# Who evicts f in the last stage: one engine, or two with half each

## The chip, the cores and the metric

The kernel runs on one core of one Trainium2 chip. The metric is device time in microseconds for one launch. Before the change three runs gave 9518.5 to 9523.6 us, median 9521.05.

## The reference, cut to what matters

The input x is 16 images of 32 channels, 256 x 256, float32. Four layers follow each other, each `x = x + layer(group_norm(x))`: a spectral convolution, four directional scans with a 1x1 convolution, a depthwise 3x3 convolution with computed kernels, and a gated attention. Only the last concerns us:

```
xb      = x in 2x2 blocks
gate    = sigmoid((max(xb) + mean(xb)) * mlp_w + 2 * mlp_b)
cat     = concat([xb * gate, x], channels)              # 64 channels
f       = conv1x1(cat) + conv_b                         # 32 channels
cm, ca  = max over channels of f, mean over channels of f
att     = conv7x7(concat([cm, ca])) + convout_b         # 32 channels
result  = sigmoid(att) * f,  added to x
```

All of it is computed in float32.

## The kernel before, in words

The last stage is `gate_attention_phase`. An image is cut into 4 quarters of 64 rows, which lie on the four groups of 32 partitions, and each quarter into 8 slabs of 8 rows. One slab of all four quarters is one unit of work `n`; there are 128 of them. Each engine runs its own program, a loop over steps `r`, and in a step it does one piece of work for several units at different lags: `at(1)` is unit `r - 1`, `at(-2)` is unit `r + 2`. Semaphores alone join the engines. For SP, POOL, ScalarE (ACT) and VectorE (DVE) 16 steps are written out, then a loop of 24 steps runs four times, then the rest is written out; TensorE (PE) has a loop of two steps.

The work on a unit, in its order:

- SP loads x into `x_in` (L1505); ACT normalises it into `xn` (L1656, `normalise`).
- DVE pools it (`pool`: `rmax` L1714, `rsum` L1715, L1720 to L1727), ACT makes the gate (L1663, `open_gate`), DVE multiplies (`product`, L1736).
- PE mixes xn and the product into four banks of PSUM, `ps` (`mix`, L1568).
- ACT evicts `ps` with a bias into `fresh`, a ring of two (L1673, semaphore `f_ready`), and copies `fresh` into `f`, a ring of twelve (L1681, `f_kept`).
- PE transposes `fresh` in two halves (`turn`, L1581) and takes the channel mean (`mean_of`, L1591); DVE takes the channel maximum of each half (`maximum`, L1745); PE turns it back (`turn_back`, L1600); ACT evicts both maps (`ca`, L1688); SP stores them to the map in HBM (`save`, L1523).
- Some ten steps later SP fetches rows of the map (`fetch_rows`, L1516), PE convolves them into the same four banks `ps` (`conv`, L1614), ACT evicts with a sigmoid into `a` (L1696, `att`), DVE multiplies `a` with the kept `f` into `o` (`apply`, L1753), and POOL adds `o` to the output with an accumulating DMA (L1548).

So `ps` serves mix and conv in turn: mix waits for the sigmoid of the conv before it, and conv waits until f of the mix before it has left. The order within a step is written by hand, by `step` of each engine. PE: mix of `r - 1`, turn half 0 and mean of `r - 2`, turn_back of `r - 3`, conv of `r - 11`, turn half 1 of `r - 2`. ACT: f of `r - 1` out of `ps`, xn of `r + 1`, copy of f, maps of `r - 3`, gate of `r + 1`, sigmoid of `r - 11`. DVE: apply, maximum half 0, pool, product, maximum half 1. SP: rows, load of `r + 2` (which waits for xn of `r + 1`), save of `r - 3`. For the first slab of an image the rows are fetched at the end of SP's step, after a wait for all stores of that image's map.

Of the kernel before, what the change touches and what calls it, by code (L numbers as in the profile page):

```python
# [8 lines left out]
ALU = mybir.AluOpType  # L9
ACT = mybir.ActivationFunctionType  # L10
# [1383 lines left out]
def gate_attention_phase(nc, top, NB, x3, io, t, norm, maps):  # L1394
# [19 lines left out]
    with Phase(nc) as mem:  # L1414
# [4 lines left out]
        f, fresh = sb("f", [P, FR, Q, 512]), sb("fresh", [P, 2, Q, 512])  # L1419
# [7 lines left out]
        bias_f, bias_a = sb("bias_f", [P, 1]), sb("bias_a", [P, 1])  # L1427
# [3 lines left out]
        sem = lambda n: phase_sem(nc, mem, ("ga_" + n))  # L1431
# [2 lines left out]
        r_full, y_out = ([sem(f"{n}{i}") for i in range(2)] for n in ("r_full", "y_out"))  # L1434
        ca_out = [sem(f"ca_out{i}") for i in range(2)]
        coef_ready, xn_ready, pooled, sig, gated = sem("coef_ready"), sem("xn_ready"), sem("pooled"), sem("sig"), sem("gated")
        mixed, f_ready, f_kept, turned, maxed, ca_ready = sem("mixed"), sem("f_ready"), sem("f_kept"), sem("turned"), sem("maxed"), sem("ca_ready")
        mapped, conved, att, scaled = sem("mapped"), sem("conved"), sem("att"), sem("scaled")
        flat = lambda v: v.rearrange("p q n -> p (q n)")
        natural = lambda v, b, k, j: bass.AP(v.tensor, b * (C * HW) + (k * RA + 2 * j) * W, [[HW, C], [QR * W, Q], [1, 512]])  # L1440
# [48 lines left out]
        with nc.Block() as block:  # L1489
# [65 lines left out]
            @block.tensor  # L1555
            def _(pe):
                pe.wait_ge(small, 16 * 17)
                pe.wait_ge(zeroed, 3)

                def mix(n):  # L1560
                    pe.wait_ge(gated, n.count())
                    if n.after(11):
                        pe.wait_ge(att, n.count(11))
                    pe.sem_inc(passed, 1)
                    for i, src in ((1, xn[:, n.r % XR, :]), (0, prod[:, :])):
                        for j in range(4):
                            for q in range(Q):
                                last = nc.tensor.matmul(ps[C * j:C * j + C, q, :], w_mix[C * q:C * q + C, i, :],  # L1568
                                                        src[C * q:C * q + C, 512 * j:512 * j + 512],
                                                        start=(i == 1), stop=(i == 0), tile_position=(C * q, C * j))  # L1570
                    last.then_inc(mixed, 1)

                def turn(n, half):
                    if half == 0:
                        pe.wait_ge(f_ready, n.count())
                    if n.after(1) or half:
                        pe.wait_ge(maxed, n.count(1) * 2 + half)
                    for q in range(Q):
                        for r in range(2):
                            c = r * W + half * P  # L1580
                            last = nc.tensor.transpose(psT[:, q, r, :], fresh[:, n.r % 2, q, c:c + P], t["ident"][:, :])  # L1581
                    last.then_inc(turned, 1)

                def mean_of(n):

                    if n.after(2):
                        pe.wait_ge(ca_ready, n.count(2))
                    pe.sem_inc(passed, 1)
                    for q in range(Q):
                        for r in range(2):  # L1590
                            nc.tensor.matmul(psM[C * q:C * q + C, n.r % 2, 1, :], mean_w[:, r, :], fresh[:, n.r % 2, q, r * W:r * W + W],  # L1591
                                             start=(r == 0), stop=(r == 1), tile_position=(0, C * q))

                def turn_back(n):

                    pe.wait_ge(maxed, n.count() * 2)
                    pe.sem_inc(passed, 1)
                    for half in range(2):
                        for q in range(Q):
                            last = nc.tensor.matmul(psM[C * q:C * q + RA, n.r % 2, 0, half * P:half * P + P], cmT[:, n.r % 2, half, q, :], t["ident"][:, :],  # L1600
                                                    start=True, stop=True, tile_position=(0, C * q))
                    last.then_inc(mapped, 1)

                def conv(m, n):
                    if n.live:
                        pe.wait_ge(f_ready, n.count())
                    pe.wait_ge(r_full[m.r % 2], m.uses(2) * 64 + 64)
                    if not n.live and m.after(1):
                        pe.wait_ge(att, m.count(1))
                    pe.sem_inc(passed, 1)  # L1610
                    for d in range(DXS):
                        for j in range(4):
                            for q in range(Q):
                                last = nc.tensor.matmul(ps[C * j:C * j + C, q, :].rearrange("p (r w) -> p r w", w=W), w_att[C * q:C * q + C, d, :],  # L1614
                                                        rows[C * q:C * q + C, m.r % 2, 2 * j:2 * j + 2, d:d + W], start=(d == 0), stop=(d == DXS - 1),
                                                        tile_position=(C * q, C * j))
                    last.then_inc(conved, 1)

                def step(at):
                    if at(1).live:  # L1620
                        mix(at(1))
                    if at(2).live:
                        turn(at(2), 0)
                        mean_of(at(2))
                    if at(3).live:
                        turn_back(at(3))
                    if at(11).live:
                        conv(at(11), at(1))
                    if at(2).live:
                        turn(at(2), 1)  # L1630

                def outer(r):
                    step(lambda lag: At(None, r - lag))

                for r in range(PE_LEAD):
                    outer(r)
                with pe.Fori(0, PE_LOOPS) as two:
                    for e in range(2):
                        step(lambda lag, e=e: Near(two * 2, PE_LEAD + e - lag))
                for r in range(PE_LEAD + PE_LOOPS * 2, TOTAL + ATT + 1):  # L1640
                    outer(r)

            @block.scalar
            def _(act):
# [21 lines left out]
                def step(at):  # L1666
                    n = at(1)
                    if n.live:
                        act.wait_ge(mixed, n.count())
                        if n.after(2):  # L1670
                            act.wait_ge(turned, n.count(2) * 2)
                            act.wait_ge(f_kept, n.count(2))
                        act.activation(flat(fresh[:, n.r % 2, :, :]), flat(ps[:, :, :]), ACT.Identity, bias=bias_f[:, 0:1]).then_inc(f_ready, 1)  # L1673
                    if at(-1).live:
                        normalise(at(-1))
                    n = at(1)
                    if n.live:
                        act.wait_ge(f_ready, n.count())
                        if n.after(FR):
                            act.wait_ge(scaled, n.count(FR))  # L1680
                        act.activation(flat(f[:, n.r % FR, :, :]), flat(fresh[:, n.r % 2, :, :]), ACT.Copy).then_inc(f_kept, 1)  # L1681
                    n = at(3)
                    if n.live:
                        s = n.r % 2
                        act.wait_ge(mapped, n.count())
                        if n.after(2):
                            act.wait_ge(ca_out[s], n.uses(2) * 64)
                        act.activation(ca[:, s, :, :], psM[:, s, :, :], ACT.Copy).then_inc(ca_ready, 1)  # L1688
                    if at(-1).live:
                        open_gate(at(-1))  # L1690
                    m = at(11)
                    if m.live:
                        act.wait_ge(conved, m.count())
                        if m.after(1):
                            act.wait_ge(scaled, m.count(1))
                        act.activation(flat(a[:, :, :]), flat(ps[:, :, :]), ACT.Sigmoid, bias=bias_a[:, 0:1]).then_inc(att, 1)  # L1696
# [6 lines left out]
            def _(dve):  # L1703
# [35 lines left out]
                def maximum(n, half):  # L1739
# [5 lines left out]
                        last = dve.tensor_reduce(out[:, :, r, :], psT[:, :, r, :].rearrange("p q (j c) -> p q j c", c=C), AX.X, ALU.max)  # L1745
                    last.then_inc(maxed, 1)

                def apply(m):
                    dve.wait_ge(att, m.count())
                    dve.wait_ge(f_kept, m.count())  # L1750
                    if m.after(2):
                        dve.wait_ge(y_out[m.r % 2], m.uses(2) * 64)
                    dve.tensor_tensor(flat(o[:, m.r % 2, :, :]), flat(a[:, :, :]), flat(f[:, m.r % FR, :, :]), ALU.mult).then_inc(scaled, 1)  # L1753

                def step(at):
# [7 lines left out]
                        product(at(1))  # L1763
                    if at(3).live:
                        maximum(at(3), 1)

                steps(dve, step)


# [114 lines left out]
```

## Time and profile before

| | us |
|---|---|
| median of three runs | 9521.05 |
| the profiled execution, its own time | 9517.94 |
| its span, first to last instruction | 9516.3 |
| PE busy in the span | 7683.6 (81%) |
| DVE busy | 7301.7 (77%) |
| ACT busy | 4190.1 (44%) |
| POOL busy | 1028.3 (11%) |

The busy times are of the whole kernel. Its stages have different limits, so the shares say little about any one of them. The stage of the change is the last; its first instructions run at about 7340 us. The mean clock granted to TensorE was 0.921 of its full speed. What is said of a stage is read from the chain of waits (the work that ended last, followed back from the end) and from the timeline (instructions of each engine in order of time).

### The profile page before, as it was taken

How to read it: one execution, taken by the hardware profiler on the slowest of the kernel's cores; microseconds unless marked ns; L12 is line 12 of the kernel's file. 1: busy time of each engine (PE TensorE's matmuls, PEld its weight loads, DVE VectorE, ACT ScalarE, POOL GpSimd, SP SyncE). 2: the span in 40 equal slices, each digit the busy share in tenths (PEclk: the TensorE clock that was granted, in tenths of full speed). 3: DMA queues.
4: the chain of work that ended last, by engine and by line, in shares of the span. 5: the costliest groups of instructions: out<-in, count | busy, mean ns of one | idle time of the engine just before them, and what ended most of it. 6: DMA issues, size and time to landing. Idle time of an engine off the chain costs nothing. (4 is left out here: it accounts for less than half of the span.)

```text
span 9516.3 us, 265417 instructions
## 1 busy us (share of the span) xinstructions
PE 7683.6 (81%) x115142; PEld 3936.5 (41%) x115142; DVE 7301.7 (77%) x6469; ACT 4190.1 (44%) x2982; POOL 1028.3 (11%) x1557
## 2 busy tenths in 40 slices
PE   8968885888888888666599789979987588888987
PEld 4553332333333333222244445434455355555554
DVE  7647776999999999799688588768833577777773
ACT  4410001444444444344366466646621455555553
POOL 0001110000000000011011111111100022222222
PEclk9979997999999999888799899989989899999999
DMA  9769996797887978677599799889978588999998
GB/s 324 251 176 349 350 337 164 214 236 223 214 234 209 242 222 218 187 197 198 142 276 274 203 264 276 238 222 274 272 173 204 99 164 167 170 171 170 171 169 132
DMA packets 1445059, 2087.96 MB, mean 219 GB/s; under 512 B 720966, under 2 KB 1091084, under 8 KB 1366924
## 3 DMA queue, kind: packets, MB, share of 16 engines
q1 hardware_dynamic: 1227404, 1534.59, 61.6%
q0 software_dynamic: 165632, 512.34, 21.4%
q10 hardware_dynamic: 51712, 37.76, 1.4%
q14 instruction: 223, 1.83, 0.1%
q8 instruction: 88, 1.44, 0.1%
HBM read 1390.67 MB, written 693.64 MB: 219 GB/s over the span
## 5 line engine op out<-in xcount | busy, mean ns | idle before, releaser
L700 PE MATMUL ve_ps<-ve_S,held_w_dir 128*128 128x512 f32 x2048 | 1146.0, 643 | 496.4 <-DVE ve_S L686 490.1
L1052 DVE TENSOR_TENSOR_SCAN sd_S<-sd_gate,sd_xn 128x2048 f32<-128x2048 f32 x256 | 1131.7, 4421 | 355.4 <-PE sd_ps L1118 314.7
L1165 PE MATMUL sd_ps_d<-sd_tile,sd_diag 32*32 32x512 f32 x27648 | 987.2, 612 | 267.3 <-ACT sd_ps_d L1017 152.0
L675 DVE TENSOR_TENSOR_SCAN ve_S<-ve_gate,ve_xn 128x1024 f32<-128x1024 f32 x512 | 1145.3, 2279 | 72.8 <-DMA ve_gate<-gates 46.6
L681 DVE TENSOR_TENSOR_SCAN ve_M<-ve_gate,ve_S 128x1024 f32<-128x1024 f32 x512 | 1145.2, 2278 | 2.8 <-DVE ve_S L678 2.8
L1056 DVE TENSOR_TENSOR_SCAN sd_M<-sd_gate,sd_S 128x2048 f32<-128x2048 f32 x256 | 1132.7, 4425 | 8.8
L1614 PE MATMUL ga_ps<-ga_rows,ga_w_att 32*32 32x512 f32 x28672 | 1022.5, 620 | 120.8 <-DMA ga_rows<-maps 88.5
L701 PE MATMUL ve_ps<-ve_M,held_w_neg 128*128 128x512 f32 x2048 | 1113.5, 627 | 0.0
L784 ACT ACTIVATE ve_img<-ve_ps 128x1024 f32<-128x1024 f32 x256 | 491.9, 1922 | 1328.6 <-PE ve_ps L701 1328.6
L700 PEld LDWEIGHTS ve_ps<-ve_S,held_w_dir 128*128 128x128 f32 x2048 | 393.2, 202 | 1115.5 <-issue 606.9
L1165 PEld LDWEIGHTS sd_ps_d<-sd_tile,sd_diag 32*32 32x32 f32 x27648 | 504.2, 104 | 724.3 <-issue 570.7
L1614 PEld LDWEIGHTS ga_ps<-ga_rows,ga_w_att 32*32 32x32 f32 x28672 | 576.3, 105 | 487.0 <-issue 301.7
L950 POOL DMA_DIRECT2D x<-sd_x x512 | 251.4, 506 | 3972.3 <-ACT sd_x L991 3935.8
L1548 POOL DMA_DIRECT2D y<-ga_o x512 | 445.8, 1253 | 2095.4 <-DVE ga_o L1753 2023.2
L701 PEld LDWEIGHTS ve_ps<-ve_M,held_w_neg 128*128 128x128 f32 x2048 | 413.1, 202 | 535.8 <-issue 535.8
L597 PE MATMUL iv_psI<-iv_fw,iv_Z 128*128 128x512 f32 x1024 | 546.6, 684 | 101.2 <-DVE iv_xin L641 88.5
L795 ACT ACTIVATE ve_xn<-ve_img,ve_coef 128x1024 f32<-128x1024 f32 x256 | 554.7, 2167 | 87.3 <-DMA ve_img<-x 40.7
L1745 DVE TENSOR_REDUCE ga_cmT<-ga_psT 128x16 f32<-128x512 f32 x512 | 329.7, 686 | 340.1 <-PE ga_psT L1581 338.9
L1152 PE MATMUL sd_ps<-sd_x_in,keep_ident 128*128 (+1 forms) x1024 | 510.9, 645 | 0.0
L1118 PE MATMUL sd_ps<-sd_S,sd_w_pos 32*32 32x512 f32 x8192 | 428.0, 615 | 79.1 <-DVE sd_S L1058 69.9
L1118 PE MATMUL sd_ps<-sd_M,sd_w_neg 32*32 32x512 f32 x8192 | 484.6, 628 | 0.0
L991 ACT ACTIVATE sd_x<-sd_ps 128x2048 f32<-128x2048 f32 x128 | 240.6, 1880 | 499.7 <-PE sd_ps L1152 499.7
(191 smaller groups left out, 10353.4 us busy)
## 6 DMA issues: line engine op xcount, KB each, us to landing
ve_gate<-gates SPq DMA_DIRECT2D x518, 512.0 KB, 5.5
sp_xin<-x SPq DMA_DIRECT2D x128, 1024.0 KB
iv_xin<-x SPq DMA_DIRECT2D x128, 1024.0 KB, 15.4
x<-iv_xin POOLq DMA_DIRECT2D x128, 1024.0 KB, 8.7
ve_img<-x SPq DMA_DIRECT2D x64, 2048.0 KB
pb<-ve_img SPq DMA_DIRECT2D x64, 2048.0 KB
sd_x_in<-x SPq DMA_DIRECT2D x512, 256.0 KB, 11.3
sd_pb_in<-pb SPq DMA_DIRECT2D x512, 256.0 KB, 5.1
```

The source lines that it names most:

```text
L597: last = nc.tensor.matmul(psI[:, (2 * op) % 4 + h, :, :].rearrange("p o w -> p (o w)"), Z[:, u, op, h * P:(h + 1) * P], fw[:, :, :].rearra ...
L675: dve.tensor_tensor_scan(flat(S[:, d, :], r), flat(gate[d], r), flat(xn, r), 0.0, ALU.mult, ALU.add).then_inc(step, 1)
L681: last = dve.tensor_tensor_scan(flat(M[:, d, :], r), flat(gate[d], r), flat(S[:, d, :], r), 0.0, ALU.mult, ALU.min)
L700: nc.tensor.matmul(out, w_pos[:, first + d, :], S[:, d, e], start=(d == 0 and extra is None), stop=False)
L701: last = nc.tensor.matmul(out, w_neg[:, first + d, :], M[:, d, e], start=False, stop=(d == 1))
L795: act.activation(xn[:, k % 2, :].rearrange("p (l r) -> p l r", r=H), img[:, u, :, k * LN:(k + 1) * LN].rearrange("p h l -> p l h"), ACT.Id ...
L1052: dve.tensor_tensor_scan(order(S[:, d, :], d), order(g, d), order(xs, d), 0.0, ALU.mult, ALU.add).then_inc(step, 1)
L1056: dve.tensor_tensor_scan(order(M[:, d, :], d), order(g, d), order(S[:, d, :], d), 0.0, ALU.mult, ALU.min).then_inc(step, 1)
L1118: last = nc.tensor.matmul(ps[C * g:C * g + C, j, :], w[C * j:C * j + C, :], src[C * j:C * j + C, 512 * g:512 * g + 512], start=start, stop ...
L1152: last = nc.tensor.matmul(ps[:, j, :], ident[:, :], x_of(n, j), start=False, stop=True)
L1165: last = nc.tensor.matmul(ps_d[C * j:C * j + C, q, :].rearrange("p (r w) -> p r w", w=W), diag[C * q:C * q + C, tap, :], tile[C * q:C * q ...
L1614: last = nc.tensor.matmul(ps[C * j:C * j + C, q, :].rearrange("p (r w) -> p r w", w=W), w_att[C * q:C * q + C, d, :], rows[C * q:C * q + C ...
```

## The change

The eviction of f is split. ACT evicts banks 0 and 1 of `ps` into `fresh` and raises `f_ready` as before; DVE evicts banks 2 and 3 in a new function `evict`, the last work of its step, and raises a new semaphore `f_half`. Whoever needs all of f (turn half 0, conv, the copy into the ring) now waits for both. DVE waits for the small constants before its loop, since it now reads the bias.

```
@@ PE, turn and conv
                         pe.wait_ge(f_ready, n.count())
+                        pe.wait_ge(f_half, n.count())
@@ ACT, step
-                        act.activation(flat(fresh[:, n.r % 2, :, :]), flat(ps[:, :, :]), ACT.Identity, bias=bias_f[:, 0:1]).then_inc(f_ready, 1)
+                        act.activation(flat(fresh[:, n.r % 2, 0:2, :]), flat(ps[:, 0:2, :]), ACT.Identity, bias=bias_f[:, 0:1]).then_inc(f_ready, 1)
...
                         act.wait_ge(f_ready, n.count())
+                        act.wait_ge(f_half, n.count())
@@ DVE
+                def evict(n):
+                    dve.wait_ge(mixed, n.count())
+                    if n.after(2):
+                        dve.wait_ge(turned, n.count(2) * 2)
+                        dve.wait_ge(f_kept, n.count(2))
+                    dve.tensor_scalar(flat(fresh[:, n.r % 2, 2:4, :]), flat(ps[:, 2:4, :]), bias_f[:, 0:1], None, ALU.add).then_inc(f_half, 1)
...
                     if at(3).live:
                         maximum(at(3), 1)
-
+                    if at(1).live:
+                        evict(at(1))
+
+                dve.wait_ge(small, 16 * 17)
                 steps(dve, step)
```

## Rows read from the trace of the kernel before

**Rows 1.** Chain of waits, an ordinary step: start us, us, what
```profile
8583.18 7.62 PE ga_ps L1614 x207
...
8590.82 1.98 ACT ga_a L1696
...
8597.75 7.61 PE ga_ps L1614 x212
```

**Rows 2.** Timeline, that step: start, us, engine, line; [idle before <-releaser]
```profile
8580.87 1.97 ACT L1673 ACTIVATE ga_fresh<-ga_ps,ga_bias_f 128x2048 f32<-128x2048 f32 x1 [2.65 <-PE ga_ps L1568]
8581.44 3.48 POOL L1548 DMA_DIRECT2D y<-ga_o  x4 [11.07 <-DVE ga_o L1753]
...
8584.94 1.23 DVE L1714 TENSOR_TENSOR ga_rmax<-ga_xn 128x1024 f32<-128x1024 f32 x1 [1.89 <-ACT ga_xn L1656]
...
8589.39 0.81 ACT L1663 ACTIVATE ga_gate<-ga_psum,keep_mlp 128x512 f32<-128x512 f32 x1 [2.29 <-DVE ga_psum L1727]
```

**Rows 3.** Lead-in: first and last mix on the chain; one rmax of the timeline
```profile
7378.33 4.09 PE ga_ps L1568 x64
...
7525.57 3.82 PE ga_ps L1568 x64
...
7430.35 1.23 DVE L1714 TENSOR_TENSOR ga_rmax<-ga_xn 128x1024 f32<-128x1024 f32 x1 [1.52 <-ACT ga_xn L1656]
```

**Rows 4.** Chain of waits at one image boundary; the fetch from the timeline
```profile
8655.53 2.09 ACT ga_xn L1656
...
8657.86 0.32 SPq L1505
...
8665.21 3.08 DMA maps<-ga_ca
...
8668.64 5.09 SPq L1516 DMA_DIRECT2D ga_rows<-maps  x8
...
8670.57 5.21 DMA ga_rows<-maps
```

**Rows 5.** Groups of instructions by shape, whole kernel: count | busy us, mean ns
```profile
L349 ACT ACTIVATE sp_B<-sp_psA 128x1024 f32<-128x1024 f32 x64 | 65.6, 1025 | 145.1 <-PE sp_psA L311 145.1
...
L641 DVE TENSOR_TENSOR iv_xin<-iv_xin,iv_psI 128x1024 f32<-128x1024 f32 x256 | 305.9, 1216 | 164.6 <-PE iv_psI L597 164.1
...
L169 DVE TENSOR_TENSOR st_dev<-bn,st_mg 128x1024 f32<-128x1024 f32 x2 | 3.0, 1514 | 0.1
```

**Rows 6.** Who waited for whom, 7550 to 9400: us in total, times, longest
```profile
PE ga_ps L1614 <- DMA ga_rows<-maps: 80.5, 14, 8.3
```

**Rows 7.** Busy time by stretch; the last two numbers: DMA share, GB/s
```profile
8375.00:8376.00 1.00, 1.00 (x12) 0.83 (x15) 0.42 (x2) 0.00 (x0) 0.00 (x0) 1.00 0.43 75
...
8690.00:8691.00 1.00, 1.00 (x14) 0.71 (x16) 0.34 (x1) 1.00 (x1) 0.65 (x2) 1.00 0.15 12
```

**Rows 8.** Timeline around a backward jump of the 24-step loop
```profile
8360.53 1.97 ACT L1673 ACTIVATE ga_fresh<-ga_ps,ga_bias_f 128x2048 f32<-128x2048 f32 x1 [2.65 <-PE ga_ps L1568]
...
8361.99 2.29 DVE L1753 TENSOR_TENSOR ga_o<-ga_a,ga_f 128x2048 f32<-128x2048 f32 x1 [3.77 <-issue]
...
8365.01 3.48 POOL L1548 DMA_DIRECT2D y<-ga_o  x4 [14.99 <-DVE ga_o L1753]
8365.09 1.84 SPq L1505 DMA_DIRECT2D ga_x_in<-y  x4
8365.40 1.22 DVE L1714 TENSOR_TENSOR ga_rmax<-ga_xn 128x1024 f32<-128x1024 f32 x1
...
8376.27 1.97 ACT L1673 ACTIVATE ga_fresh<-ga_ps,ga_bias_f 128x2048 f32<-128x2048 f32 x1 [3.83 <-PE ga_psT L1581]
```

**Rows 9.** Timeline after the boundary of rows 4
```profile
8669.50 3.48 POOL L1548 DMA_DIRECT2D y<-ga_o  x4 [11.79 <-issue]
...
8675.92 9.19 PE L1614 MATMUL ga_ps<-ga_rows,ga_w_att 32*32 32x512 f32 x224 [5.38 <-DMA ga_rows<-maps]
...
8685.35 1.90 SPq L1516 DMA_DIRECT2D ga_rows<-maps  x4
```

More of the change, by code:

```diff
@@ L1436, in gate_attention_phase @@
         coef_ready, xn_ready, pooled, sig, gated = sem("coef_ready"), sem("xn_ready"), sem("pooled"), sem("sig"), sem("gated")
-        mixed, f_ready, f_kept, turned, maxed, ca_ready = sem("mixed"), sem("f_ready"), sem("f_kept"), sem("turned"), sem("maxed"), sem("ca_ready")
+        mixed, f_ready, f_half, f_kept, turned, maxed, ca_ready = sem("mixed"), sem("f_ready"), sem("f_half"), sem("f_kept"), sem("turned"), sem("maxed"), sem("ca_ready")
         mapped, conved, att, scaled = sem("mapped"), sem("conved"), sem("att"), sem("scaled")
@@ L1606, in conv @@
                         pe.wait_ge(f_ready, n.count())
+                        pe.wait_ge(f_half, n.count())
                     pe.wait_ge(r_full[m.r % 2], m.uses(2) * 64 + 64)
```

## The prediction, made before the changed kernel had run

> **What bounds the kernel now.** The change touches only the last stage (lines 1394 to 1767, from about 7340 us of the span to its end), so I read that stage alone: first the chain of waits, to see which engine sets a step; then the timeline of the same step, to see what lies beside the chain; then the places where the chain leaves its pattern. A step is one slab of 8 rows in each quarter of an image; there are 128.
>
> In an ordinary step [rows 1] the chain is TensorE's own order, with one visit to ScalarE: conv 7.62 us, ScalarE's sigmoid `a` 1.98 to 8592.80, then mix, turn, mean and turn_back, 4.95 together to 8597.75, and the next conv. From conv to conv that is 8597.75 - 8583.18 = 14.57 us. ScalarE's eviction of f, the instruction that the change splits, is not in this chain. The reader should see why in [rows 2]: it starts at 8580.87 and takes 1.97, so it ends at 8582.84, and the conv that waits for it begins at 8583.18 [rows 1] because TensorE is busy until then with turn, mean and turn_back. The eviction already has cover in TensorE's own work.
>
> It is on the chain in three other places. (a) The lead-in, the first eleven mixes, has no conv: [rows 3] show a mix every (7525.57 - 7378.33)/10 = 14.72 us, and VectorE's `rmax` there begins when ScalarE's `xn` arrives, which ScalarE makes right after the eviction. (b) At each image's first conv, TensorE waits for rows of the map that the image before it has just written: 14 such waits, 80.5 us [rows 6]. The chain there [rows 4] runs xn 8655.53, SP's four loads of x from 8657.86, SP's four stores of the map, their landing at 8665.21 + 3.08 = 8668.29, SP's fetch of rows, its landing at 8670.57 + 5.21 = 8675.78. (c) Three backward jumps of the 24-step loop.
>
> **The change part by part.** *Prices.* ScalarE's eviction goes from 128x2048 (1.97 [rows 2]) to 128x1024; the same engine evicts 128x1024 of PSUM elsewhere in 1.025 us [rows 5], so everything that ScalarE does after it starts 0.94 us earlier. VectorE's new `tensor_scalar` of 128x1024 from PSUM has no row. From below I bound it by those 1.025 us, from above by the slowest 128x1024 elementwise operation of VectorE, 1.514, and I take 1.216, a 128x1024 operation that reads PSUM [rows 5]. The added waits of `f_half` in turn, conv and the copy to the ring cost nothing: f_half comes at 8580.87 + 1.22 = 8582.09, conv could not start before 8583.18 and the copy follows xn. The wait for `small` ahead of VectorE's loop is covered, since its first work needs an xn that needs `small` too.
>
> *The ordinary step.* TensorE's chain stays at 14.57. But `evict` is the last thing of VectorE's step and waits for the mix, and behind it in VectorE's queue stand apply, maximum, pool and product; ScalarE's gate waits for pool, and ScalarE's sigmoid `a` stands behind the gate. Apply used to run beside the mix; now it starts after it. That makes a second ring. From the eviction's start: 1.15 for evict (1.22 less about 0.07 of overlap), 3.41 for apply and the first maximum back to back (8361.99 to 8365.40 [rows 8]), 4.45 for pool until the gate starts (8584.94 to 8589.39 [rows 2]), so the gate starts at +9.01; it takes 0.81, so `a` could start at +9.82, where it starts now at 8590.82 - 8580.87 = +9.95 [rows 1, 2]. The ring fits with 0.13 us to spare: price 0. If evict takes 1.514 the ring is 0.17 too long, over about 100 ordinary steps 17 us. That is the cost if the cover is gone.
>
> *The lead-in.* xn starts 0.94 earlier. VectorE's evict (1.22) and maximum end before xn does, as VectorE idles before rmax there (1.52 [rows 3]). Ten intervals: -9.4 us.
>
> *The image boundary.* xn, and with it the loads, goes 0.94 earlier. A second thing moves: POOL writes y after apply. Now it issues 0.57 us after the eviction's start (8581.44 [rows 2]); afterwards apply ends 1.15 + 2.29 = 3.44 after it and y is issued about 0.7 later, at +4.2. So the loads of x (at +3.3) get ahead of y, and y now lies over the stores of the map. What that does the trace shows once by chance: in a jump step y and the loads are issued together (8365.01 and 8365.09 [rows 8]), and the DMA engines run dry between 8375 and 8376 (share 0.43 [rows 7]), 10 to 11 us after the loads' start; at the boundary the stores land 8668.29 - 8657.86 = 10.4 after the loads' start. So reordering by itself gains nothing that I can count; I take 1.0 us, the earlier xn. Then the rows: now their fetch meets the next slab's y, issued at 8669.50 [rows 9]. Afterwards that y comes 3.6 later, at about 8673, behind a fetch that starts near 8668. A fetch that meets no y is issued at 8685.35 and is through within 8690 to 8691 (share 0.15 [rows 7]), some 4.9 from its first issue; at the boundary fetch and landing take 8675.78 - 8668.64 = 7.1, so 2.3 go, and a little more on the mean, since the mean wait is 80.5/14 = 5.75 and this one's is 5.38 [rows 6, 9]. I take 2.4. Together 3.4 us at each of 14 boundaries: -47.6. Bounds: 0 (contention comes back as much as it goes) and 5.75, the whole wait. What is late next is still the rows, by some 2.3 us.
>
> The Trainium skill's page "DMA: Bandwidth & Descriptors", section "Queues, rings and completion order", has each DMA engine go round-robin between the queues that have work. By that rule the stores would not stand behind y and would land earlier than I count. The jump step above does not show it clearly, so it is a rival below.
>
> *The jumps.* In the jump step of [rows 8] VectorE stands still 3.77 us before apply. It did so beside mix and turn; now the pause follows evict, inside the ring. The eviction starts there at 8360.53, evict would end at 8361.75, and with the whole pause after it apply would start at 8365.52 instead of 8361.99, 3.5 later; with all of evict beside the pause, 2.3. I take 3.0, less about 0.95 because ScalarE's own pause (3.83, ending at 8376.27) is followed by a half eviction: +2.05, three times, +6.2 us.
>
> *Sum.* -9.4 - 47.6 + 6.2 = -50.8. The profiled execution took 9517.94 (its span is 9516.3), so 9467; the median of the runs shown is 3.1 us above it: **9470 us**.
>
> **The rivals.**
> 1. *The boundary gives nothing.* DMA work is only reordered: the stores land after all of x and y, later by what xn is earlier, and rows wait as before. For it: the 10.4 us in the jump step equals the boundary's. Against: the next y is late in any case. -9.4 + 6.2 - 14 x (0 to 0.94) = -3 to -16: about 9512.
> 2. *The whole wait goes.* The stores share with y instead of queueing behind it; conv then starts when TensorE is ready, and with no long idle before it it runs at 7.62 instead of the 9.19 of [rows 9]. For it: conv is slow after every such wait. Against: the jump step. -9.4 + 6.2 - 80.5 - 14 x 1.57 = -106: 9415.
> 3. *Slower: VectorE's ring sets the step.* y's 3.48 us of issuing on POOL, which today fall on VectorE's idle time and a maximum, fall on rmax, rsum and the gate's inputs afterwards. If the two hold each other up, or evict is dear, each 0.1 us beyond the spare 0.13 costs about 10 us; a third of 3.48 (1.16) gives +103, less the 51: 9573. It outweighs the gains from about 0.65 us. Against: in [rows 8] rmax ran beside that very issuing in 1.22, and beside none in 1.23 [rows 2]. For: the spare time is only 0.13.
> That the change does not split the eviction can be left out; the two halves are independent banks.
>
> **How the numbers follow.** Forecast 0.52 (its own range 9440 to 9495), rival 1 0.21, rival 2 0.13, rival 3 0.14. A measurement here tells about 0.2%, 19 us, from no change: faster is below 9502, slower above 9540. Faster: 0.52 + 0.13 + 0.05 of rival 1 = 0.70; same 0.16; slower 0.14. The range reaches from 9425, most of the way to rival 2, to 9535, which takes in rival 1 and a ring that is up to 0.65 us too long.
>
> **What would show it.** Conv to conv in an ordinary step still 14.57, with `a` starting as conv ends; apply starting after evict and not beside the mix; the lead-in's mixes 13.8 apart; the wait of conv for rows near 2.3 us instead of 5.75, with y issued after the rows' fetch; the steps at the jumps about 2 us longer. Wrong would be: an idle time of `a` that ends on the gate, in many steps; a VectorE operation made longer beside POOL's issuing; a wait for rows that stays above 5 us.

## The result and the profile after

Before, 9523.55 us (median of 20 runs, 9513.55 to 9534.62); after, 9502.82 us (20 runs, 9486.69 to 9520.64). The ratio is 0.9976, 95% interval 0.9969 to 0.9982: 0.24% faster, some 21 us where 51 were forecast. The profiled execution of after took 9495.83 us with a span of 9494.2, the granted clock was 0.921 in both. The sign and the range held; the size did not.

The ordinary step is as forecast. The timeline of the changed kernel (start, us, engine, line, shape, idle before it and what ended that) answers [rows 1, 2]:

```profile
8569.11 1.11 ACT L1675 ACTIVATE ga_fresh<-ga_ps,ga_bias_f 128x1024 f32<-128x1024 f32 x1 [2.65 <-PE ga_ps L1568]
8569.14 1.28 DVE L1756 TENSOR_SCALAR ga_fresh<-ga_ps,ga_bias_f 128x1024 f32<-128x1024 f32 x1 [2.03 <-PE ga_ps L1568]
8570.34 2.28 DVE L1763 TENSOR_TENSOR ga_o<-ga_a,ga_f 128x2048 f32<-128x2048 f32 x1
8571.35 7.64 PE L1616 MATMUL ga_ps<-ga_rows,ga_w_att 32*32 32x512 f32 x224
...
8573.31 3.49 POOL L1548 DMA_DIRECT2D y<-ga_o  x4 [11.04 <-DVE ga_o L1763]
8573.74 1.22 DVE L1717 TENSOR_TENSOR ga_rmax<-ga_xn 128x1024 f32<-128x1024 f32 x1
...
8578.21 0.81 ACT L1665 ACTIVATE ga_gate<-ga_psum,keep_mlp 128x512 f32<-128x512 f32 x1 [3.72 <-DVE ga_psum L1730]
...
8579.03 1.97 ACT L1699 ACTIVATE ga_a<-ga_ps,ga_bias_a 128x2048 f32<-128x2048 f32 x1
...
8583.65 1.11 ACT L1675 ACTIVATE ga_fresh<-ga_ps,ga_bias_f 128x1024 f32<-128x1024 f32 x1 [2.65 <-PE ga_ps L1568]
```

Both halves are out by 8570.42, and conv starts at 8571.35 behind TensorE's own work. `apply` begins when `evict` is through. `a` starts at 8579.03 with no idle time before it, as conv ends (8571.35 + 7.64 = 8578.99) and the gate ends (8579.02): the second ring is just as long as TensorE's. From eviction to eviction 8583.65 - 8569.11 = 14.54 us.

The lead-in, ScalarE's timeline, first eviction and the eleventh (before, they lay 147.09 apart, as the mixes of [rows 3] do):

```profile
7390.77 1.11 ACT L1675 ACTIVATE ga_fresh<-ga_ps,ga_bias_f 128x1024 f32<-128x1024 f32 x1 [5.79 <-PE ga_ps L1568]
...
7528.43 1.11 ACT L1675 ACTIVATE ga_fresh<-ga_ps,ga_bias_f 128x1024 f32<-128x1024 f32 x1 [5.37 <-PE ga_ps L1568]
```

137.66 in ten intervals, 13.77 each: 9.4 us less.

An image boundary in the timeline of after, the answer to [rows 4] and [rows 9]:

```profile
8641.82 1.12 ACT L1675 ACTIVATE ga_fresh<-ga_ps,ga_bias_f 128x1024 f32<-128x1024 f32 x1 [2.65 <-PE ga_ps L1568]
...
8642.84 2.08 ACT L1658 ACTIVATE ga_xn<-ga_x_in,ga_coef 128x2048 f32<-128x2048 f32 x1
...
8645.17 1.82 SPq L1505 DMA_DIRECT2D ga_x_in<-y  x4
...
8646.01 3.49 POOL L1548 DMA_DIRECT2D y<-ga_o  x4 [11.05 <-DVE ga_o L1763]
...
8647.43 3.44 SPq L1523 DMA_DIRECT2D maps<-ga_ca  x4
...
8656.13 4.41 SPq L1516 DMA_DIRECT2D ga_rows<-maps  x8
...
8663.00 9.79 PE L1616 MATMUL ga_ps<-ga_rows,ga_w_att 32*32 32x512 f32 x224 [4.33 <-DMA ga_rows<-maps]
```

The loads now come ahead of y and y lies over the stores. The stores' landing still decides when SyncE can fetch, and the chain of waits there shows it longer than the 3.08 of [rows 4]; the rows' landing is a little shorter than their 5.21:

```profile
8650.17 5.60 DMA maps<-ga_ca
...
8658.06 4.81 DMA ga_rows<-maps
```

Who waited for whom in after, 7550 to 9385 us. Before, the gate's line was 258.6, and the rows' line 80.5 [rows 6] (its 14 waits lie in this stretch too):

```profile
ACT ga_gate L1665 <- DVE ga_psum L1730: 427.0, 115, 7.9
...
PE ga_ps L1616 <- DMA ga_rows<-maps: 63.2, 14, 5.4
```

The wait per boundary went from 5.75 to 4.51 us, not to 2.3. The gate's wait for VectorE grew, as the tighter ring makes it, and its longest is 7.9: that is a jump step, whose timeline answers [rows 8]:

```profile
8345.89 1.28 DVE L1756 TENSOR_SCALAR ga_fresh<-ga_ps,ga_bias_f 128x1024 f32<-128x1024 f32 x1 [2.14 <-PE ga_ps L1568]
...
8348.09 7.64 PE L1616 MATMUL ga_ps<-ga_rows,ga_w_att 32*32 32x512 f32 x224
...
8351.74 2.29 DVE L1763 TENSOR_TENSOR ga_o<-ga_a,ga_f 128x2048 f32<-128x2048 f32 x1 [4.57 <-ACT ga_f L1684]
...
8359.47 0.81 ACT L1665 ACTIVATE ga_gate<-ga_psum,keep_mlp 128x512 f32<-128x512 f32 x1 [7.86 <-DVE ga_psum L1730]
...
8360.18 1.95 ACT L1699 ACTIVATE ga_a<-ga_ps,ga_bias_a 128x2048 f32<-128x2048 f32 x1
...
8362.28 2.02 PE L1568 MATMUL ga_ps<-ga_xn,ga_w_mix 32*32 32x512 f32 x32 [5.52 <-ACT ga_a L1699]
...
8369.30 7.64 PE L1616 MATMUL ga_ps<-ga_rows,ga_w_att 32*32 32x512 f32 x224
```

VectorE stands still from the end of `evict` (8347.17) to 8351.74. The ACT line named there is the one that happened to end last; `apply` needs an `f` copied more than ten steps earlier. Conv had ended at 8355.73, `a` waits until 8360.18, and TensorE stands 5.52 us before the mix. From conv to conv 21.21 us.

The same sums over the whole stage, from the starts of all convs and evictions in both profiled executions (us, after less before):

| place | forecast | measured |
|---|---|---|
| lead-in, 10 intervals, 14.71 to 13.77 | -9.4 | -9.4 |
| 14 boundaries, interval 20.36 to 19.12 | -47.6 | -17.3 |
| the interval behind each boundary, 16.57 to 16.32 | | -3.5 |
| 3 jumps, what each and the two steps behind it add to 14.54 a step: 3.5 to 18.1 | +6.2 | +14.6 |
| 78 other steps, 14.570 to 14.546 | 0 | -1.9 |
| sum | -50.8 | -17.5 |

The first seven conv intervals (121.2 to 115.8) and those past the 116th (132.2 to 125.4) give 12.2 more. I assign neither: in the variants of after below they went from 110.7 to 127.0 and from 125.1 to 133.0, and a variant of before had 114.9 and 131.2. The stages ahead of this one, whose code is the same, began it 8.3 us later in after's profiled run. So the 21 us of the medians bear out the table's 17.5 only as far as such stretches stand still.

### The profile page after: what moved, and what is told of

It is laid out like the page before. It is cut to its first block and busy times, and to the rows that moved or that the text cites. A ratio compares the mean times of both kernels' runs of the same rounds, so it can differ in the third digit from the quotient of the medians.

```text
span 9494.2 us, 266017 instructions
## 1 busy us (share of the span) xinstructions
PE 7685.8 (81%) x115142; PEld 3936.6 (41%) x115142; DVE 7438.5 (78%) x6597; ACT 4082.0 (43%) x2982; POOL 1031.0 (11%) x1557
## 5 line engine op out<-in xcount | busy, mean ns | idle before, releaser
L1007 ACT ACTIVATE sd_tile<-sd_staged 128x2560 f32<-128x2560 f32 x96 | 224.4, 2338 | 536.0 <-DVEq L1063 216.6
```

## The experiments

Two steps are to be explained: why a boundary gave 1.24 us and not 3.4, and why a jump took 4.9 us more and not 2.05. In the tables below, "stores landed" is the fetch's first issue, counted like the others from the start of f's eviction, a mean over the 14 boundaries.

**Does the second slab's fetch hold the first?** SyncE issues eight fetches back to back, four for each of two slabs (8656.13, x8). The second four wait for nothing, and conv needs only the first four. They were put behind the step's loads and stores, once in after and once in before.

```diff
-                    if at(10).live and at(10).k:
+                    if at(10).live and at(10).k > 1:
                         fetch_rows(at(10))
...
-                    if at(10).live and not at(10).k:
+                    if at(10).live and at(10).k <= 1:
                         fetch_rows(at(10))
```

> The changed kernel, with SP's second fetch of rows of an image (slab 1) issued behind the load and the store of its step instead of right behind the first fetch. My theory for the boundary term that I overrated: the first fetch is slow because the four DMAs of the second fetch follow at once and share the engines, not because it meets y. Alone it should take about 5 us from first issue to landing instead of 6.7: the mean wait for rows falls from 4.5 us to about 2.8, the boundary interval from 19.1 to about 17.4, the total by some 24 us to 9479. Rival: the fetch has a floor of its own, or is held up by what is left of y: wait 4.5 and total 9503 stay.

> The kernel before with the same edit on SP alone. It tells whether the second fetch or y holds up the first one there, where y is issued 0.3 to 1 us after the fetch. My theory: both share; without the second fetch the landing gets shorter by 0.5 to 1.5 us, the mean wait for rows goes from 5.75 to about 4.8, the total from 9523 to about 9510. If y alone is what holds it up in the kernel before, nothing changes: 9523.

Measured: 9497.91 us, ratio to before 0.9976 [0.9964, 0.9987], as after itself; and 9515.69 against 9516.99, 0.9997 [0.9989, 1.0006]. The theory falls. The run shows something better, a fetch with only its own rows in flight for its first 3 us. Timeline:

```profile
8031.45 1.90 SPq L1516 DMA_DIRECT2D ga_rows<-maps  x4
...
8038.11 9.13 PE L1616 MATMUL ga_ps<-ga_rows,ga_w_att 32*32 32x512 f32 x224 [4.55 <-DMA ga_rows<-maps]
```

Still 6.66 us from first issue to conv (6.67 on the mean). The packet counts of the DMA engines from 8031.4 to 8036 and from there to 8038.1:

```profile
DMA packets 490, 0.51 MB, mean 111 GB/s; under 512 B 48, under 2 KB 481, under 8 KB 484
...
DMA packets 85, 0.38 MB, mean 183 GB/s; under 512 B 25, under 2 KB 40, under 8 KB 40
```

Between 512 B and 2 KB, the size of a row, there are 481 - 48 = 433 in the first stretch and 40 - 25 = 15 in the second: 448 in all, the four fetches of 114.6 KB. The 15 all start before 8036.5 (22 - 7 = 15 from 8036 to there, 18 - 18 = 0 behind it), and by the packet records the last of them ends at 8036.66. TensorE starts 1.45 us later; over the 14 boundaries of this run it is 1.28 to 1.63, 1.45 on the mean. So the time at which the last row has moved, which the prediction took for the landing, is not the time at which the waiting engine gets its signal. The Trainium skill, page "SBUF — State Buffer", section "The DMA setup-cost knee", has a roughly fixed 2 us in every transfer, mostly the wait for the last byte's confirmation ahead of the semaphore. The 1.45 us here lie behind the last row, and another 0.93 us pass between the first issue and the first row, 2.4 us together, near the page's figure.

**Is y over the stores what keeps them?** In this run POOL writes 16 of each 512 elements of y, so most of that DMA's bytes are left out; its issuing and all order stay.

```diff
-                            pool.dma_start(natural(x3, m.b(), m.k, j), o[C * j:C * j + C, m.r % 2, :, :],
+                            pool.dma_start(narrow(x3, m.b(), m.k, j), o[C * j:C * j + C, m.r % 2, :, 0:16],
```

> The changed kernel, leaving out most of the last DMA: of each 512 elements of y only 16 are added, so that part of the output is not written; all semaphores stay. It measures what y costs at the boundary. My theory: the fetch has a floor of its own, so it still takes 6.5 to 6.9 from issue to conv; the stores land at about +11.3 instead of +14.4 with only the loads ahead of them; the boundary interval falls to about 16. Rival (the number I used in the prediction): without any y a fetch lands within about 5 us.

Measured once: 9424.37 us. One boundary of its timeline:

```profile
8600.61 1.11 ACT L1676 ACTIVATE ga_fresh<-ga_ps,ga_bias_f 128x1024 f32<-128x1024 f32 x1 [2.65 <-PE ga_ps L1569]
...
8604.80 3.48 POOL L1549 DMA_DIRECT2D y<-ga_o  x4 [11.06 <-DVE ga_o L1764]
8606.22 3.44 SPq L1524 DMA_DIRECT2D maps<-ga_ca  x4
...
8612.69 4.50 SPq L1517 DMA_DIRECT2D ga_rows<-maps  x8
...
8619.58 7.63 PE L1617 MATMUL ga_ps<-ga_rows,ga_w_att 32*32 32x512 f32 x224 [2.12 <-DMA ga_rows<-maps]
```

Stores landed at +11.98 on the mean, against +14.45 in after: y costs 2.5 us there. The fetch, without y, takes 6.93, exactly what it takes in after. That is its own length, not a residue of contention. And conv, after an idle time of 2.12, took 7.63 here; after 4.33 it took 9.79 in after. Nine of this run's 14 convs took that little; the other five took 9.0 to 9.2 after waits of much the same length. The DMA queues of after between 8651 and 8656 (packets, MB, share of 16 engines) show y's queue, q0, over the loads' and stores' q1:

```profile
q0 software_dynamic: 462, 0.84, 93.3%
q1 hardware_dynamic: 123, 0.16, 10.5%
```

**Does y's later place give the boundary's gain?** Here VectorE does `apply` first and `evict` behind it, so POOL issues y 0.62 us behind the eviction's start, as before the change.

```diff
                     if at(ATT).live:
                         apply(at(ATT))
+                    if at(2).live:
+                        evict(at(2))
...
-                    if at(1).live:
-                        evict(at(1))
```

> The changed kernel, with evict behind apply (apply runs beside the mix again, then evict). y is issued early again, about 0.6 us after the eviction starts instead of 4.2. My theory: moving y only reorders DMA work, so the stores of the map land about 10.5 us after the loads of x start in either order, and the boundary interval (mean conv to conv 20.36 before, 19.12 after) stays within 0.5 us of 19.1; the jump steps fall to 17 or 18, since the pause lies ahead of evict; lead-in unchanged at 13.8 per mix; total about 9495. Rival: what the boundary gained came from y's later place, not from the earlier xn: then the boundary interval goes back to about 20.2, the wait for rows to about 5.6, and the total is near 9510.

Measured: 9496.2, ratio 0.9972 [0.996, 0.9984]; the boundary's interval was 18.66 us, so the gain did not come from y's later place. Its wait for rows, 7550 to 9385 us:

```profile
PE ga_ps L1616 <- DMA ga_rows<-maps: 56.6, 14, 6.5
```

| at a boundary, us | before | after | apply first |
|---|---|---|---|
| loads issued | 4.17 | 3.32 | 3.32 |
| y issued | 0.62 | 4.22 | 0.62 |
| stores landed | 14.86 | 14.45 | 13.98 |
| fetch to conv | 7.77 | 6.93 | 6.94 |
| conv starts | 22.64 | 21.38 | 20.91 |

The earlier loads alone are worth 14.86 - 13.98 = 0.88, close to the 0.85 by which they come earlier. Putting y over the stores takes 0.47 of it back. The fetch lost its 0.83 in both, although y's next issue is 1.2 us behind the fetch here (15.17 against 13.98) and 4.3 us in after (18.78 against 14.45); before, it was 0.33 behind. So that part is real, but 0.8 is all of it.

**Can the stores or the fetch be moved out of the load's way?** Three runs put the stores ahead of the loads on SyncE's queue at a boundary: in after, with `evict` a step later (next experiment), and with `apply` first.

```diff
                         fetch_rows(at(10))
+                    if at(3).live and at(3).k == NA - 1:
+                        save(at(3))
                     if at(-2).live:
                         load(at(-2))
-                    if at(3).live:
+                    if at(3).live and at(3).k < NA - 1:
                         save(at(3))
```

> The changed kernel; SP, in the step that stores the last slab of an image's map, issues the four stores before the four loads of x instead of behind them. After the first runs my theory of the boundary is: from the eviction's start the loads go at +3.3, the stores land at about +14.4 whatever y does, because 1 MB of loads is ahead of them in SP's queue and 1 MB of y beside them, and the fetch then takes 6.9, of which 6.7 are its own. With the stores ahead of the loads (issued +5.6 to +8.4) they should land near +11, conv start near +18: boundary interval 19.1 to about 16.3, the wait for rows from 4.5 to about 1.6, total 9503 to about 9464. The loads come 5 us later, which nothing at the boundary waits for. Rival: y alone holds the stores (they land when y is through, about +14): no change in interval or total.

> Evict at the head of the next step (the first experiment) together with the stores ahead of the loads. If the two terms are independent, as my theory has it (one is VectorE's pause at three jumps, the other SP's queue at fourteen boundaries), the gains add: first experiment 9488, less what the stores-first kernel gains over the changed kernel, about 39: 9449. Rival: the jump gain came through the boundary (later steps) and they do not add.

> Evict behind apply (y issued early, at +0.6) together with the stores ahead of the loads. y is through at about +9.6 there, so the stores, issued from +5.6 to +8.4 with no loads ahead of them, should land at about +10.5, sooner than with y late: boundary interval about 15.6 to 16, total about 9496 - 42 = 9454. Rival: the place of y does not matter, interval as in the stores-first kernel.

Measured: 9540.45 (1.0019 [1.001, 1.0028]), 9539.46 (1.0012 [1.0003, 1.0021]) and 9502.77 (0.9976 [0.9967, 0.9986]); all three expectations missed. In the first the stores landed at +15.08, no earlier: y took the share of the DMA engines that the loads had left. The fetch then ran beside the loads and took 9.11, and the loads came too late for the next step's xn. Waits of that run, 7550 to 9385:

```profile
PE ga_ps L1618 <- DMA ga_rows<-maps: 102.6, 14, 8.7
ACT ga_xn L1660 <- DMA ga_x_in<-y: 61.7, 14, 5.7
```

With y early (the third run) the stores did land at +12.05, some 2 us sooner, and the fetch beside the loads gave it back with 9.57.

So a last run issued stores, the fetch of the first rows, then the loads, on top of the kernel with `apply` first.

```diff
+                    if at(3).live and at(3).k == NA - 1:
+                        save(at(3))
+                        if at(10).live:
+                            fetch_rows(at(10))
                     if at(-2).live:
                         load(at(-2))
-                    if at(3).live:
+                    if at(3).live and at(3).k < NA - 1:
                         save(at(3))
-                    if at(10).live and not at(10).k:
+                    if at(10).live and not at(10).k and not at(3).live:
                         fetch_rows(at(10))
```

> The kernel of e2_apply_first, with SyncE's queue at an image boundary in the order stores, fetch of the next rows, load of the coming input: neither loads nor fetch lie beside the stores. Theory (the boundary is a chain of stores, some 12 us behind the eviction when nothing shares the lanes, and a fetch of 6.9 us): the conv starts about 19 us behind the eviction, not 20.9, 15 to 25 us less than e2, 9471 to 9481. Rival (the input of the next step, loaded last, comes late and the next step waits for it, as in e5_stores_first): no gain, 9496 or more, with a wait of ScalarE's conversion for its input.

Measured: 9501.79, ratio 0.9981 [0.9972, 0.999]: the rival. Timeline at a boundary, and the waits, 7550 to 9385:

```profile
8648.03 1.89 SPq L1516 DMA_DIRECT2D ga_rows<-maps  x4
...
8650.30 2.21 SPq L1505 DMA_DIRECT2D ga_x_in<-y  x4
...
8654.86 7.63 PE L1620 MATMUL ga_ps<-ga_rows,ga_w_att 32*32 32x512 f32 x224 [1.09 <-DMA ga_rows<-maps]
8660.06 2.10 ACT L1662 ACTIVATE ga_xn<-ga_x_in,ga_coef 128x2048 f32<-128x2048 f32 x1 [7.48 <-DMA ga_x_in<-y]
```

```profile
ACT ga_xn L1662 <- DMA ga_x_in<-y: 95.4, 14, 7.5
...
PE ga_ps L1620 <- DMA ga_rows<-maps: 12.2, 13, 1.2
```

The wait for rows is gone (the boundary's interval is 15.48 us), and the same time stands one step later at xn (the next is 20.41; the two together 35.89, against 18.66 + 16.35 = 35.01 in the kernel with `apply` first). At a boundary some 1 MB of x, the stores, 1 MB of y and two fetches share the 16 DMA engines within one step, and in the orders tried here the order only chose who waits. A second buffer for x would let the loads come later; that was not tried.

**Is the pause at the loop's jump what the late steps pay?** Three steps of after took 21.13, 21.20 and 19.17 us. First, `evict` was moved to the head of the next step's program, so that the jump lies ahead of it and not behind it.

```diff
                 def step(at):
+                    if at(2).live:
+                        evict(at(2))
                     if at(ATT).live:
                         apply(at(ATT))
...
-                    if at(1).live:
-                        evict(at(1))
```

> The changed kernel, with evict moved from the end of VectorE's step to the head of the next one: the order of all instructions stays, only the backward jump of the 24-step loop now falls ahead of evict instead of behind it. My theory: the three long steps of the changed kernel (conv to conv 21.1, 21.2 and 19.2 us, against 15.6 before) are long because VectorE's pause for the jump, 5.4 us, sits between evict and apply, inside VectorE's ring. Ahead of evict most of it lies beside the wait for the mix: the three steps should fall to about 17 us, the total by about 10 us to 9493. Rival: the pause costs what it costs wherever it falls (it is ScalarE's or TensorE's own jump that sets these steps): they stay at 19 to 21 and the total at 9503.

Measured: 9487.8, ratio 0.9961 [0.9948, 0.9974]. The same jump in its timeline:

```profile
8341.58 1.11 ACT L1675 ACTIVATE ga_fresh<-ga_ps,ga_bias_f 128x1024 f32<-128x1024 f32 x1 [2.65 <-PE ga_ps L1568]
...
8344.04 1.28 DVE L1756 TENSOR_SCALAR ga_fresh<-ga_ps,ga_bias_f 128x1024 f32<-128x1024 f32 x1 [4.50 <-issue]
8345.24 2.28 DVE L1763 TENSOR_TENSOR ga_o<-ga_a,ga_f 128x2048 f32<-128x2048 f32 x1
```

The pause now overlaps the wait for the mix, `evict` is 2.46 us late, and the three jumps cost 6.5 us instead of 18.1. Second, the body of the loop was doubled, which leaves one backward jump of three: alone, and with the first edit.

```diff
-    FR, XR, IM = 12, 2, 3
+    FR, XR, IM = 12, 2, 6
```

> The kernel after with six steps per unrolled third instead of three doubled: the loop body is 48 steps and runs twice, so that one backward jump is left where there were three. Theory (VectorE's pause behind the eviction at each backward jump is what the changed kernel pays, 18.1 us over three jumps): some 12 us go, about 9491 us, ratio to the kernel before near 0.9965; two of the three late steps read like ordinary ones. Rival (the late steps are of the step's place in the row of images, not of the jump): unchanged, about 9503.

> The eviction at the head of the next step (as in the run e1_evict_next_step) and the body of 48 steps, run twice. Theory: of the 6.5 us over three jumps that e1 still paid about 2.2 stay, so 9484 us, some 4 below e1. Rival (a pause at a jump grows with the length of the body): three times the pause at the one jump, 9488 as e1.

Measured: 9484.91, ratio 0.9964 [0.9951, 0.9978], and 9481.07, ratio 0.996 [0.9947, 0.9974], the lowest median of all, though its interval overlaps those of the other two. VectorE in the first of them, at the place of a former jump and at the one that is left:

```profile
7959.80 1.28 DVE L1756 TENSOR_SCALAR ga_fresh<-ga_ps,ga_bias_f 128x1024 f32<-128x1024 f32 x1 [2.10 <-PE ga_ps L1568]
7961.00 2.28 DVE L1763 TENSOR_TENSOR ga_o<-ga_a,ga_f 128x2048 f32<-128x2048 f32 x1
...
8328.15 1.28 DVE L1756 TENSOR_SCALAR ga_fresh<-ga_ps,ga_bias_f 128x1024 f32<-128x1024 f32 x1 [2.15 <-PE ga_ps L1568]
8333.46 2.29 DVE L1763 TENSOR_TENSOR ga_o<-ga_a,ga_f 128x2048 f32<-128x2048 f32 x1 [4.03 <-ACT ga_f L1684]
```

The three late steps are 14.54, 21.00 and 14.54 here: where the jump went, the pause went, and the one that stayed (4.03) is no longer than after's 4.57. What the jumps cost is 6.6 us in the first run and 2.2 in the second, as expected from after's 18.1 and 6.5; twice the body did not lengthen the pause. The totals of single runs move less surely than these steps: the intervals of after and of its doubled loop overlap.

## Why the prediction was right or wrong

**Right.** The lead-in (-9.4), though to the tenth by luck: ScalarE's half took 1.11, so xn came 0.86 earlier and not 0.94, and in the variants below whose lead-in has the same code the ten intervals took 136.5 to 139.1. The ordinary step at 14.55, with the second ring just fitting: `evict` took 1.28 and not 1.22, ScalarE's half 1.11 and not 1.03, and the gate came at +9.10 instead of +9.01, with `a` on time. Rival 3 fell with it: `rmax` beside POOL's issuing took 1.22, as in [rows 2] without it.

**Wrong: the fetch, forecast 2.4 us a boundary, measured 0.84.** This is the step that failed, 14 x 1.56 = 22 us. The mechanism was right, y did move behind the fetch and the fetch got shorter, but the price was read from a row that shows something else. [rows 7] say when the DMA engines stop being busy after a lone fetch, read there as 4.9 us. That was set against 7.1 us from issue to the landing that releases conv, which is a semaphore's. The last row of the lone fetch ended at 8690.66, 5.3 us after its issue, and the signal comes some 1.4 us behind the last row: 6.7. A fetch that meets no y takes 6.7 to 6.9 from issue to conv in four kernels, against 7.77 before. The comparison should have been landing with landing: the chain's own row, 5.21 before [rows 4], had only some tenths to give, as 4.81 after shows.

**Wrong: the earlier loads, forecast 1.0 us, measured 0.41.** The loads did bring 0.88 (apply first). That y now lies over the stores took 0.47 back. The prediction counted the reordering as free, because the jump step's loads, y and stores ended at much the same time; but there y and the loads were issued together, and here y comes 0.9 behind them, just ahead of the stores. The two terms together make 1.25 of 3.4: the mean wait, 4.51.

**Wrong: the jumps, forecast +6.2, measured +14.6.** Again the place was right, the pause behind `evict` and inside the ring, and the size was off, 4.9 us each instead of 2.05. The prediction had `apply` start 1.46 + 3.0 = 4.46 behind the eviction, on the guess that part of `evict` would run beside the pause; it starts 5.43 behind it on the mean (5.53, 5.89, 4.88), later than its upper end of 1.46 + 3.5. VectorE's idle time ahead of `apply` was 4.21, 4.57 and 3.56: about as long as before the change (3.71, 3.77 and 4.13), so `evict` hid no more of the pause than the maximum that used to stand last. An ordinary step has `apply` at +1.23, so the ring is 4.2 late. To that comes what the prediction left out: TensorE, after some 5 us without work, makes its mix slowly, 8366.53 - 8362.28 = 4.25 us from its start to the next eviction instead of 2.51 (8581.14 to 8583.65 in an ordinary step), 1.6 more on the mean of three. The clock granted to TensorE there was 0.50 of full speed, its lower level of 1.2 GHz; in the ordinary step's mix it was 1.00. 4.2 + 1.6 is nearly all of 18.1/3 = 6.0; before, it was 3.5/3 = 1.2.

**The rivals.** Rival 1, that the boundary gives nothing, is half true of the stores and not of the whole. Rival 2, an even share with y, is excluded by the queues: y's had 93.3% of the DMA engines' time while the stores were under way, and the waits for rows did not go. The Trainium skill's rule that the prediction set beside it, the turns between queues in "DMA: Bandwidth & Descriptors", section "Queues, rings and completion order", did not come out as an equal part for the stores here: 0.84 MB went through y's queue and 0.16 through that of loads and stores in those 5 us.

## What to carry over

Price a transfer that an engine waits for from issue to the start of the waiting instruction; the time at which its last row had moved was some 1.4 us too early here, and 14 times so. A pause of an engine with slack costs nothing until its slack is used up: before an instruction that others wait for goes into an engine's program, look at what lies between it and the engine's next work at the loop's jump, put it where the pause falls on a wait, or make the loop longer. Where loads, stores and write-backs share the DMA engines within one step, another order can move the wait rather than remove it, as it did here.

## What had not been expected of the hardware

VectorE is idle for 3.6 to 4.6 us at each backward jump of this loop, before the change as after it, and 4.03 when the body has twice as many instructions. The Trainium skill, page "Runtime: NRT & Kernel Launch", section "Instruction fetch mechanics", says that a taken branch whose target lies outside the pages held forces a fetch before execution goes on; the runs agree that the jump is the cause. In after's chain of waits VectorE's sequencer stands at the loop's line for 5.40 us, the first 1.1 of them beside the end of `evict`:

```profile
8346.05 5.40 issue
8351.45 0.06 DVEq L1483
```

Within VectorE's idle time there, as in the other two jumps of after, the DMA queue that the profile names `instruction` moves two packets of 8 KB (at 8347.83 and 8349.07); at the place of the former jump in the long loop, 7945 to 7964 us, it moves none. For which engine they are the profile does not say, so a fetch fits but is not shown to be VectorE's.

TensorE's conv after a wait for rows took 9.79 us after 4.33 us of idle time, 9.13 after 4.55, and 7.63 after 1.09. The granted clock tells these apart: it was 0.50 of full speed, the lower level of 1.2 GHz, from 8663 to 8667 us in after, where conv began at 8663.00, and 1.00 from 8668 us on; it was 0.59 in the first 3.9 us of the conv after 4.55, and 1.00 during the conv after 1.09. The wait just ahead does not settle it alone, as waits near 2.1 us were followed by 7.63 and by 9.13 when y was left out. On the mean of the 14 boundaries conv took 9.42 in after, 8.17 without y and 7.63 in the run that fetches before it loads, so ending such a wait gains up to 1.8 us more than the wait itself; the change at hand stopped short of that.
